# Router logits from x's norm and a widened output projection, with reordered VectorE and GpSimd steps, in a cross-attention and mixture-of-experts kernel

### What does this kernel compute?

```python
x = x + cross_attention(layernorm(x), ctx)      # 128 sequences of 128 tokens, 16 heads of 16, biases on q, k, v, o
y = layernorm(x)
router = sigmoid(y @ gate_w + gate_b)           # 16 experts
values, indices = top_k(router, 2); values /= values.sum()
out = y + mlp(y, shared) + sum_k values[k] * mlp(y, experts[indices[k]])
# mlp(y, wg, wu, wd) = (silu(y @ wg) * (y @ wu)) @ wd, inner width 128
```

### What was edited?

1. Each batch's logits come from two parts. From x: x's normalised transposed rows (already there for the queries) times `router_c`, the router's weights with their column means taken off, scaled back by the spread of x's norm (`spread1`, on GpSimd), plus a bias; this is made six steps after the batch's norm, and kept in `x_logits`. From attention: the output projection's weights get 16 more columns, `wo @ router_c`, so that one matmul gives 272 columns instead of 256. VectorE adds the two (`logits`) and multiplies the sum with the second norm's factor when it makes the key. The transposes of the second norm's rows on TensorE and their copy on ScalarE are gone.
2. The folded weights are made once, in steps 5 and 6.
3. The PSUM places are dealt anew: output projection, ranks and counts in b7, transposes of x and the logits of x in b6.
4. VectorE makes the low fp16 halves of a projection in the next step, behind the maxima's halves, instead of at the step's own end; ranks and keys come ahead of the normalisation of x.
5. GpSimd does the residual sum `x_res` between the two scatters.
6. `TAIL0` goes from 48 to 46: two more pairs of the end use the second set of PSUM banks.

```diff
-    TAIL0 = SPLIT // 2 - HELD + 2
+    TAIL0 = SPLIT // 2 - HELD
...
-        ps_wo = b6[:, 0:D]
+        ps_wo = b7[:, 0:D + E]
         ps_ot = b6[:, D:2 * D].rearrange("p (c t) -> p c t", c=DC)
-        ps_xn = b7[:, 0:D].rearrange("p (c t) -> p c t", c=DC)
-        ps_x2 = b7[:, D:2 * D].rearrange("p (c t) -> p c t", c=DC)
-        ps_rank = b7[:, 0:E]
-        ps_router = b7[:, E:2 * E]
+        ps_xn = b6[:, 0:D].rearrange("p (c t) -> p c t", c=DC)
+        ps_rank = b7[:, D + E:D + 2 * E]
+        ps_router = b6[:, 0:E]
...
# GpSimd
+            def spread(b):
+                after(pool, S["rstd1_done"], b)
+                after(pool, S["x_logits_kept"], b.before(8))
+                g.tensor_tensor(spread1[b.slot8][:], ve1[b.slot][:], mv1[b.slot][:, 2:3], ALU.mult
+                                ).then_inc(S["spread1_done"], 1)
...
-                for m in range(2):
-                    if q.exists():
-                        scatter_free(q, m)
-                        stand(q, m)
-                        scatter(q, m)
+                if q.exists():
+                    scatter_free(q, 0)
+                    stand(q, 0)
+                    scatter(q, 0)
                 if r.exists():
...
                     g.tensor_tensor(x_res[r.slot8][:], x_sb[r.slot8][:, 0:D], attn_bias[:],
                                     ALU.add).then_inc(S["x_res_done"], 1)
+                if q.exists():
+                    scatter_free(q, 1)
+                    stand(q, 1)
+                    scatter(q, 1)
                 if n.exists():
                     norm_pow(n, ve1, mv1, S["ve1_done"], S["xn_done"], S["rstd1_done"])
+                if a.exists():
+                    if a.number == 0:
+                        pool.wait_ge(S["folded"], 1)
+                    after(pool, S["x_logits_kept"], a)
+                    g.tensor_tensor(x_logits[a.slot8][:], x_logits[a.slot8][:], router_bias[:],
+                                    ALU.add).then_inc(S["x_logits_done"], 1)
+                if n.exists():
+                    spread(n)
...
# ScalarE
-                if p.exists():
-                    after(act, S["xn_turned"], i)
-                    after(act, S["x2_turned"], p)
-                    after(act, S["logits_made"], p.before(2))
-                    copy(xn2_t[p.slot][:], ps_x2).then_inc(S["x2_kept"], 1)
...
+                if a_.exists():
+                    after(act, S["x_logits_made"], a_)
+                    after(act, S["spread1_done"], a_)
+                    after(act, S["logits_done"], a_.before(8))
+                    a.activation(x_logits[a_.slot8][:], ps_router, ACT.Identity, scale=spread1[a_.slot8][:, 0:1]
+                                 ).then_inc(S["x_logits_kept"], 1)
...
# VectorE, after the maxima and their halves
+                for job in projections_at(i.before(1)):
+                    kind = job.slot4
+                    after(dve, S["hi_done"], job)
+                    after(dve, halves_out[kind], quad_of(job).before(1), 48 if kind < 2 else 32)
+                    v.scalar_tensor_tensor(qk_lo[kind][:], ps_proj(job), qk_bias[:, kind:kind + 1], qk_hi[kind][:],
+                                           ALU.add, ALU.subtract).then_inc(S["lo_done"], 1)
                 if w.exists():
...
-                    v.tensor_tensor(x1[w.slot][:], ps_wo, x_res[w.slot8][:], ALU.add).then_inc(S["x1_done"], 1)
+                    v.tensor_tensor(x1[w.slot][:], ps_wo[:, 0:D], x_res[w.slot8][:], ALU.add).then_inc(S["x1_done"], 1)
+                    after(dve, S["x_logits_done"], w)
+                    v.tensor_tensor(logits[w.slot][:], ps_wo[:, D:D + E], x_logits[w.slot8][:], ALU.add
+                                    ).then_inc(S["logits_done"], 1)
...
+                if k.exists():
+                    after(dve, S["rank_made"], k)
...
+                    v.tensor_tensor(rank[k.slot][:], ps_rank, region_start[:, part_of(k), :], ALU.add).then_inc(S["rank_done"], 1)
+                if w.exists():
+                    with_eps(w, mv2, ve2, "mv2_done", "ve2_done", "rstd2_done")
+                if p.exists():
+                    after(dve, S["logits_done"], p)
+                    after(dve, S["rstd2_done"], p)
+                    after(dve, S["key_done"], p.before(1))
+                    v.scalar_tensor_tensor(key[p.slot][:], logits[p.slot][:], mv2[p.slot][:, 2:3], gate_bias[:],
+                                           ALU.mult, ALU.add).then_inc(S["biased_done"], 1)
                 if n.exists():
                     normalise_x(n)
...
-                if w.exists():
-                    with_eps(w, mv2, ve2, "mv2_done", "ve2_done", "rstd2_done")
-                if k.exists():
-                    after(dve, S["rank_made"], k)
-                    after_up_to(dve, S["logits_made"], p)
...
-                if p.exists():
-                    after(dve, S["logits_made"], p)
-                    after(dve, S["key_done"], p.before(1))
-                    v.tensor_tensor(key[p.slot][:], ps_router, gate_bias[:], ALU.add).then_inc(S["biased_done"], 1)
...
-                for job in projections_at(i):
-                    kind = job.slot4
-                    after(dve, S["hi_done"], job)
...
-                    v.scalar_tensor_tensor(qk_lo[kind][:], ps_proj(job), qk_bias[:, kind:kind + 1], qk_hi[kind][:],
-                                           ALU.add, ALU.subtract).then_inc(S["lo_done"], 1)
...
# TensorE
+            def turn_to_fold():
+                pe.wait_ge(setup_done, 1)
+                for d in range(DC):
+                    for c in range(DC):
+                        m = t_(b7[:, (DC * d + c) * P:(DC * d + c + 1) * P], wo_sb[:, c, d * P:(d + 1) * P], ident[:])
+                m.then_inc(S["folding"], 1)
...
+            def fold():
+                pe.wait_ge(S["folding"], 3)
+                for c in range(DC):
+                    for d in range(DC):
+                        mm(b7[:, c * E:(c + 1) * E], o_un[0][:, DC * d + c, :], router_c[:, d, :], d == 0, d == DC - 1)
...
                 if w.exists():
                     after(pe, S["o_done"], w)
-                    after(pe, S["x1_done"], w.before(1))
+                    after_up_to(pe, S["xnt_kept"], i.before(1))
+                    after_up_to(pe, S["x_logits_kept"], a.before(1))
...
                     after(pe, S["ot_kept"], w)
+                    after(pe, S["logits_done"], w.before(1))
+                    after(pe, S["rank_done"], k.before(1))
                     for c in range(DC):
                         m = mm(ps_wo, o_t[w.slot][:, c, :], wo_sb[:, c, :], c == 0, c == DC - 1)
...
-                if i.exists() or p.exists():
-                    after(pe, S["biased_done"], p.before(1))
-                    after(pe, S["rank_done"], k.before(1))
-                    after_up_to(pe, S["xnt_kept"], i.before(1))
...
-                if p.exists():
-                    after(pe, S["xn2_done"], p)
-                    for c in range(DC):
-                        m = t.transpose(ps_x2[:, c, :], xn2[p.slot4][:, c * P:(c + 1) * P], ident[:])
-                    m.then_inc(S["x2_turned"], 1)
...
                     after(pe, S["chosen_bf_done"], k)
                     after(pe, S["seen_done"], k.before(1))
-                    after(pe, S["x2_kept"], p)
-                    after(pe, S["xnt_kept"], i)
+                    after(pe, S["x1_done"], w)
+                    after(pe, S["logits_done"], w)
                     mm(ps_rank, earlier[:], chosen_bf[k.slot][:], True, False)
...
-                if p.exists():
-                    after(pe, S["x2_kept"], p)
+                if a.exists():
                     after(pe, S["xnt_kept"], i)
                     for c in range(DC):
-                        m = mm(ps_router, xn2_t[p.slot][:, c, :], router_sb[:, c, :], c == 0, c == DC - 1)
-                    m.then_inc(S["logits_made"], 1)
+                        m = mm(ps_router, xn_t[quad_of(a).slot][:, c, a.slot4 * P:(a.slot4 + 1) * P], router_c[:, c, :],
+                               c == 0, c == DC - 1)
+                    m.then_inc(S["x_logits_made"], 1)
```

More of the change, by code:

```diff
@@ L135, in xattn_moe_kernel @@
     LEAD = 8
+    KNOWN = 6
     SLOTS = H // 2
@@ L192, in xattn_moe_kernel @@
         wv_sb = sb("wv_sb", [P, DC, D])
-        wo_sb = sb("wo_sb", [P, DC, D])
+        wo_sb = sb("wo_sb", [P, DC, D + E])
         router_sb = sb("router_sb", [P, DC, E])
+        router_c = sb("router_c", [P, DC, E])
+        router_bias = sb("router_bias", [P, E])
         gu_sb = sb("gu_sb", [P, DC, 2 * I])
@@ L257, in xattn_moe_kernel @@
         xn2 = [sb(f"xn2_{n}", [P, WIDE]) for n in range(4)]
-        xn2_t = two("xn2_t", [P, DC, P])
+        spread1 = [sb(f"spread1_{n}", [P, 1]) for n in range(8)]
+        x_logits = [sb(f"x_logits{n}", [P, E]) for n in range(8)]
+        logits = two("logits", [P, E])
         key = two("key", [P, E])
@@ L343, in room_of @@
```

(114 more changed lines are left out.)

### What did one profiled run look like?

One profiled execution on the slowest core, in us unless ns is written; L12 is line 12 of the kernel. 1 busy time (PEld: TensorE's weight loads), 2 busy tenths in 40 slices (PEclk: granted clock), 3 DMA queues, 4 the chain that ended last, 5 costly groups with the idle time before them and its releaser, 6 DMA issues.

```text
span 1781.1 us, 60533 instructions
## 1 busy us (share of the span) xinstructions
PE 1721.1 (97%) x18460; PEld 1326.9 (74%) x18460; DVE 1516.5 (85%) x6256; ACT 1089.7 (61%) x2658; POOL 895.5 (50%) x1608
## 2 busy tenths in 40 slices
PE   6899999999999999999999997999999999999988
PEld 3567666666666666666666665889999989999977
DVE  5789899998999999999999987777777778888878
ACT  2465666656565565666656653555555567777777
POOL 3255565555555555555555554756666552222310
PEclk9999999999999999999999999999999999999999
DMA  7766677777777777777676642545555568888878
GB/s 202 182 183 187 185 198 211 200 197 205 208 193 212 188 208 207 190 195 191 178 188 190 170 135 88 173 151 167 165 164 168 164 198 262 265 266 264 278 256 274
DMA packets 237541, 352.08 MB, mean 198 GB/s; under 512 B 32035, under 2 KB 187044, under 8 KB 229028
## 3 DMA queue, kind: packets, MB, share of 16 engines
q1 hardware_dynamic: 211108, 276.61, 56.2%
q0 software_dynamic: 26112, 71.60, 11.7%
HBM read 196.79 MB, written 151.29 MB: 195 GB/s over the span
## 4 chain that ended last, share of the span: by engine, by line
PE 86%; DVE 7%; issue 3%; DVEq 1%; DMA 1%; ACT 1%; POOL 0%; SPq 0%; POOLq 0%; ACTq 0%
PE b L1227 49%; PE ps_s L1227 23%; PE b L1307 3%; PE ps_s L1414 3%; PE b L1271 2%; DVE neg_max L867 2%; PE b L1293 1%; PE b L1445 1%; PE ps_s L1302 1%; PE b L1298 1%; DVEq L395 1%; DVE k_room L1172 1%; DVE xn_t L1165 1%; DMA q_room<-halves 1%; DVE v_room L1121 1%
## 5 line engine op out<-in xcount | busy, mean ns | idle before, releaser
L663 POOL DMA_INDIRECT expert_out<-probs,dest x288 | 282.4, 981 | 306.7 <-ACT probs L679 168.5
L587 POOL TENSOR_TENSOR mv<-ve,minus_half 128x1 f32<-128x1 f32 x256 | 142.7, 557 | 367.0 <-DVE ve L837 367.0
L1227 PE MATMUL ps_s<-xn_t,probs 128*128 128x128 f32 x2304 | 305.4, 276 | 4.6 <-DVE v_room L1121 4.6
L867 DVE TENSOR_REDUCE neg_max<-ps_s 128x8 f32<-128x1024 f32 x256 | 300.3, 1215 | 5.7 <-PE ps_s L1227 5.7
L601 POOL DMA_INDIRECT expert_in<-xn,slot_int x256 | 261.3, 1021 | 71.5 <-issue 70.7
L693 ACT ACTIVATE probs<-ps_s 128x1024 f32<-128x1024 f32 x256 | 248.1, 1021 | 70.8 <-PE ps_s L1227 70.8
L1227 PEld LDWEIGHTS ps_s<-xn_t,probs 128*128 128x128 f32 x2304 | 280.8, 192 | 4.9 <-issue 4.8
L1227 PE MATMUL b<-v_room,k_room 128*128 128x256 f32 x576 | 176.8, 389 | 6.1 <-DVE k_room L1172 2.4
L1118 DVE COPY probs<-eg_sb 128x512 f32 x288 | 126.4, 439 | 45.0 <-PE ps_s L1227 31.5
L762 ACT ACTIVATE xn_t<-ps_s 128x128 f32<-128x128 f32 x288 | 79.8, 277 | 133.9 <-PE ps_s L1227 133.9
L679 ACT ACTIVATE probs<-b 128x256 f32<-128x256 f32 x288 | 110.3, 383 | 78.4 <-PE b L1227 74.9
(11 more groups left out here) (176 smaller groups left out, 3907.2 us busy)
## 6 DMA issues: line engine op xcount, KB each, us to landing
x_all<-expert_in SPq DMA_DIRECT2D x288, 129.0 KB, 2.3
k_room<-halves SPq DMA_DIRECT2D x128, 256.0 KB, 4.2
q_room<-halves SPq DMA_DIRECT2D x128, 256.0 KB, 4.0
q_room<-expert_out SPq DMA_DIRECT2D x64, 512.0 KB, 5.3
halves<-qk_hi SPq DMA_DIRECT2D x192, 128.0 KB
x_all<-in_x SPq DMA_DIRECT2D x128, 128.0 KB, 3.8
c_t<-in_ctx_t SPq DMA_DIRECT2D x32, 512.0 KB, 5.0
halves<-qk_lo SPq DMA_DIRECT2D x128, 128.0 KB
```

What stands on the lines that cost most here:

```text
L587: g.tensor_tensor(target[b.slot][:, 2:3], source[b.slot][:], minus_half[:], ALU.pow).then_inc(done, 1)
L663: g.indirect_dma_start(ys_dram[:, :], bass.IndirectOffsetOnAxis(ap=dest[four_of(d).slot4][:, d.slot4:d.slot4 + 1], axis=0), ye[d.slot8], N ...
L867: v.tensor_reduce(neg_max[s.slot][:, pair:pair + 2, :], ps_s[:, pair:pair + 2, :].rearrange("p r (c t) -> p r c t", c=HC), axis=AX.X, op=A ...
L1227: return t.matmul(dst, left, right, start=first, stop=last, skip_group_check=shared)
```

### What were the times without the change?

| | before |
|---|---|
| median of three runs | 1783.73 us |
| the profiled execution: its time, its span | 1782.87 us, 1781.1 us |
| TensorE matmuls (PE) busy over the span | 1721.1 us (97%) |
| VectorE (DVE), ScalarE (ACT), GpSimd (POOL) busy | 1516.5 (85%), 1089.7 (61%), 895.5 us (50%) |
| stretch 600 to 1000 us, inside attention: PE, DVE, ACT, POOL busy | 399.24, 363.85, 243.01, 231.58 us of 400 |
| stretch 1600 to 1781 us, the end: PE, DVE, ACT busy | 170.13, 151.98, 137.75 us of 181 |
| granted TensorE clock, share of full speed, 600 to 1000 us | 1.00 |
| chain that ended last: PE, DVE, issue | 86%, 7%, 3% |

### Faster or slower?

The kernel needs nearly the same time, 0.49% less.

The changed kernel takes 1775.43 us (median of four runs, 1773.25 to 1777.92) against 1784.48 us before (1783.16 to 1786.61): a ratio of 0.9951, 95% interval 0.9938 to 0.9964. That is 9.05 us less, where 20.5 us less were forecast; the time lies above the range of 1753 to 1774 us. The profiled execution took 1777.92 us, the longest of the four, with a span of 1776.1 us; the span of the profiled execution before was 1781.1 us.

What follows compares the result with a forecast made beforehand. The prediction took TensorE to be the bound, busy 399 of 400 us in mid-attention. Net 0.16 us a step over 128 steps gave 20.5 us, so 1783.7 - 20.5 = 1763 us, range 1753 to 1774.

Steps and rivals of the forecast that it cites:

- What leaves TensorE shortens the step: TensorE's step in attention: two transposes out (0.22 us), 16 columns in four passes added (0.06 us), net 0.16 us a step.
- The low halves moved behind the maxima let them begin sooner: VectorE's step: maxima begin 0.2 to 0.25 us sooner, covering TensorE's earlier arrival at the maxima's transpose.
- The maxima's transpose must not hold this back: TensorE's wait for VectorE's maxima: earlier maxima cover it; its 0.18 us in the chain looks partly like a wait.
- VectorE still fits into 8.05 us: VectorE's step: one small sum (about 0.17 us) on 7.5 us busy, fewer waits on ScalarE and GpSimd; still fits.
- Start and end give and take about the same: Folding weights costs 1 to 2 us at the start; the drain's shorter key path and two extra pairs return about that.
- The way to end slower: VectorE's later sums hold b7, TensorE waits before the ranks 0.2 us or more a step; about 1789 us; slower 0.05.

### Why was the prediction wrong, and what in it held?

**What leaves TensorE shortens the step, by 0.16 us or a little more: right.** Taking out two transposes (0.22 us) and adding 16 columns to four passes (0.06 us) was to bring the step from 8.22 to 8.05 us and the kernel to 1763 us. Once the one disturbed instruction was given another form, the median step was 8.03 us, 0.19 us less than the 8.21 us before, and the kernel took 1760.84 us, 23.3 us less than the kernel before on the same chip. The 16 columns cost 14 ns a pass, against the 15 ns summed.

**The low halves moved behind the maxima let them begin sooner, which covers TensorE's earlier arrival: right, by 0.19 us where 0.2 to 0.25 were forecast.** The maxima began 0.44 us after the scores instead of 0.63 us, held then by the scores themselves. (The prediction put the 0.63 at 0.56 us: it took the scores' start from the chain of waits, 782.74 us, and the maxima's from the timeline, where the scores start at 782.67 us.) With the low halves put back at the end, the step was 8.21 us, as before the change, and the kernel took 1780.3 us.

**"The maxima's transpose must not hold this back": this is the step that failed.** The prediction took VectorE's chain from the maxima to that transpose at the durations of before, and looked only at what it waits for. It did not put GpSimd's list beside it. Before the change GpSimd's second scatter ended 1.90 us after the scores began and its residual sum 2.66 us, both ahead of the little copy of the maxima's high halves at 3.01 us. In the changed kernel the second scatter ends at 3.19 us and the copy starts at 2.83 us (all medians). Most of the shift is GpSimd's: its first scatter begins 0.63 us later against the scores, and the residual sum (0.7 us) now lies ahead of the second one; the copy itself moved by 0.18 us. The copy finishes only when the scatter does: 322 ns on average instead of 175. As the chain has almost no slack, each such delay is a delay of the whole step, by about 0.12 us or 0.22 us according to the copy's length (0.29 or 0.39 us); the step was 8.16 us in the median instead of 8.03. **This conflict is the main cause of the missed gain.** It is shown, not argued: replacing that copy by a reduce of the same numbers, with every place and wait kept, took the kernel from 1775.4 to 1760.8 us, with the scatter still running over it.

The traces agree on which instructions are held: the copy ended within 0.05 us of GpSimd's scatter or sum, the reduce kept its 170 ns under both, and the two-input difference was stretched to 281 ns on average beside GpSimd's sum (with both scatters ahead of the sum and the reduce in the copy's place), but not beside a scatter (175 ns). They differ on "the whole instruction": in the changed kernel, of the copies between 200 and 1000 us that started while a scatter ran, the five that did so 0.29 to 0.50 us after the scatter's start took 174 or 175 ns, and those that started 0.57 us or more after it ended with it. So by these traces a scatter holds a copy only in its second half. That a port is what the two share is the page's account; the runs show the conflict and not the port.

**"VectorE still fits into 8.05 us": right, without the conflict.** With the reduce, steps of 8.03 us ran, and in 95 of 99 steps between 200 and 1000 us VectorE was ready for the maxima before the scores were.

**Start and end give and take about the same: right within 2 us, though the two extra pairs show no gain.** The two profiled executions are 5.0 us apart, less than the 9.05 us between the medians. The changed kernel's sixth copy of the maxima, where the steady steps begin, came 1.3 us later (87.55 instead of 86.22 us); the steady steps gave 6.6 us, the drain's last five intervals 1.7 us (35.9 instead of 37.6 us), and from the last copy to the end it took 1.9 us more (695.1 instead of 693.2 us). How much of the late start is the folding of the weights isn't shown: in the four variants of the changed kernel that copy came at 83.7 to 88.3 us. From the last copy to the end they took 691 to 695 us (1777.8 - 1085.4, 1793.1 - 1099.2, 1763.0 - 1071.8, 1759.2 - 1064.1), so nothing of a gain by the two more double-banked pairs is to be seen; they weren't tried alone, and what they are worth stays open.

**The way to end slower (the later residual and logits sums hold the ranks' bank b7): did not come.** In the stretch 600 to 1000 us the only other engine that TensorE's matmuls are listed as waiting for is VectorE, for the maxima's halves (3.2 us in all); its weight loads wait for the same halves (16.2 us, against 10.2 before) and for ScalarE's copy of the turned maxima (8.2 us, against 8.0). The real danger was of the same size but elsewhere: with both scatters ahead of the residual sum, as in the kernel before, the sum lies over the copy for longer (464 ns), and the kernel took 1794.3 us, slower than before the change. Moving the residual sum between the scatters, which the prediction gave no weight, was therefore worth about 19 us here; on the kernel before, it cost 3.2 us.

### What carries over to other kernels?

When VectorE's work moves in time, GpSimd's can move with it. Lay GpSimd's list beside the new times, not only the semaphores: this conflict had no waiting row, it showed as a longer duration of an untouched instruction that ends at the same moment as GpSimd's. Compare the min, median and max of each instruction on the critical chain before and after. On that chain prefer a form that doesn't conflict (here a reduce over an axis of length one for a copy), which cost nothing by itself here (170 ns against 174).

### What did the runs show of the hardware?

- A copy of only 16 numbers a partition is held for up to 0.5 us: it takes 174 ns alone, 299 (median) in the changed kernel, where it meets a scatter, and 446 (median) where it meets GpSimd's sum, up to 676 ns.
- A held copy ends at a fixed distance from GpSimd's instruction: 0.02 to 0.03 us ahead of a scatter's recorded end, about 0.04 us behind a sum's. GpSimd's spans are rough, so these distances aren't a delay by themselves.
- A scatter of 0.99 us holds a copy only in its second half: started 0.29 to 0.50 us into the scatter it took 0.17 us (five cases), started 0.57 us into it 0.40 us.
- A copy is held by starting second. With both scatters put ahead of the residual sum, one copy started 0.05 us ahead of the sum. It took 0.17 us, and the next instruction, with two inputs, took 0.53 us instead:

```profile
779.95 0.17 DVE L918 CAST max_parts<-neg_max 128x16 bf16<-128x16 f32 x1
780.00 0.64 POOL L659 TENSOR_TENSOR x_res<-x_all,attn_bias 128x256 f32<-128x256 f32 x1
780.16 0.53 DVE L921 TENSOR_TENSOR max_parts<-neg_max,max_parts 128x16 bf16<-128x16 f32 x1
```

- The two-input difference kept its 174 to 176 ns under a scatter in 88 steps with the copy made a reduce. There is one exception, in the kernel before: at 546.95 us, 0.37 us into a scatter, it took 731 ns. What held it there is open.
- The large maxima reduces, which read PSUM, run under a scatter and a sum almost untouched: 1219 ns in the changed kernel against 1215 before.
